# Other engine orders ahead of the eight steps of a graph network, and a last residual added in PSUM, on eight cores

## The edit

The orders of all engines until the eight steps are others. On TensorE the awake stages among the transposes grow, the flag that says whether the adjacency has a low part is read in a stage of its own (haslow) ahead of the first neighbour products, and the recurrence (sv), the powers (pw1) and q come behind the second layer's neighbour product. On ScalarE the copies follow, the tripling of x comes earlier and the rounding of the node vectors (nv) after the start of the steps. In the last layer a new stage (base) writes the residual's high and low part into PSUM by products with the identity, and the scatter adds to it; the statistics and the normalisation read PSUM. The last normalisation goes in two groups instead of three, shared by ScalarE and VectorE, and the output in three stores, one of them from ScalarE's queue.

```diff
@@ -31,28 +31,29 @@
 
 
 ORDER = {
-    "tensor": """awake.0.16 loop.0 z.0 bt.0 bt.1 awake.6.3 bt.2 z.1 bt.3 loop.1 n1hi.0 rrow chk n1hi.1 n1mid n1low v n1lo.0
-        n1lo.1 pw0 pair2.0 sv.6 pw1 pair2.1 sv.5 q.0 neigh2 sv.4 pw2 q.1 sv.3 q.2 awake.1.2 t1.0 sv.2 sv.1 g.0.0
-        t1.1 sv.0 g.0.1 hi.7 soft.0 g.1.0 lo.7 g.1.1 hi.6 lo.6 q.3 hi.5 soft.1 g.2.0 lo.5 g.2.1 hi.4 edges lo.4 q.4
-        turn hi.3 g.3.0 lo.3 g.3.1 hi.2 lo.2 weights hi.1 g.4.0 lo.1 g.4.1 picked hi.0 lo.0 awake.2.15 t2.0 l2.0
-        t2.1 l2.1 l2.2 l2.3 awake.3.16 score0 gather0 awake.4.2 gather qv.0 score qv.1 awake.4.6 spread turnsum
-        awake.3.3 share awake.5.1 wout awake.5.2 scatter""",
-    "scalar": """w1 xt.0 bh.0 bh.1 z.0 xt.1 bh.2 bt.0 bt.1 bt.2 rdiag bt.3 z.1 w2 mean rrow lowt v vc.1 sig h1.0.0 h1.0.1 pw0
-        h1.1.0 vc.2 sv.6 h1.1.1 pw1 vc.3 triple sv.5 z2 q.0 nv vc.4 sv.4 vc.5 vc.6 vc.7 vc.8 q.1 sv.3 rstd.0.0
-        norm.0.0 q.2 t1.0 sv.2 rstd.0.1 norm.0.1 sv.1 t1.1 sv.0 init soft.0 g.7 even.0 g.6 q.3 rowsum.0 g.5 soft.1
+    "tensor": """awake.0.16 loop.0 z.0 bt.0 awake.6.6 bt.1 awake.6.4 bt.2 z.1 bt.3 chk rrow loop.1 haslow n1hi.0 n1hi.1 n1mid
+        n1low n1lo.0 n1lo.1 v pair2.0 pw0 pair2.1 neigh2 pw1 q.0 sv.6 pw2 sv.5 q.1 awake.1.1 t1.0 sv.4 sv.3 g.0.0
+        sv.2 t1.1 q.2 sv.1 sv.0 g.0.1 hi.7 g.1.0 lo.7 g.1.1 soft.0 hi.6 lo.6 q.3 hi.5 soft.1 g.2.0 lo.5 g.2.1 hi.4
+        edges lo.4 q.4 turn hi.3 g.3.0 lo.3 g.3.1 hi.2 lo.2 weights hi.1 g.4.0 lo.1 g.4.1 picked hi.0 lo.0
+        awake.2.15 t2.0 l2.0 t2.1 l2.1 l2.2 l2.3 awake.3.16 score0 gather0 awake.4.2 gather qv.0 score qv.1
+        awake.4.6 spread turnsum awake.3.3 share base.0 base.1 wout base.2 base.3 awake.5.1 scatter""",
+    "scalar": """w1 xt.0 bh.0 bh.1 z.0 xt.1 bh.2 bt.0 bt.1 w2 bt.2 rdiag bt.3 z.1 mean rrow lowt triple v vc.1 sig h1.0.0
+        h1.0.1 h1.1.0 h1.1.1 pw0 z2 pw1 vc.2 q.0 sv.6 vc.3 vc.4 sv.5 rstd.0.0 norm.0.0 vc.5 vc.6 vc.7 vc.8 q.1 t1.0
+        sv.4 rstd.0.1 norm.0.1 sv.3 sv.2 t1.1 q.2 sv.1 sv.0 init nv g.7 soft.0 even.0 g.6 q.3 rowsum.0 g.5 soft.1
         edges g.4 even.1 q.4 rowsum.1 g.3 rowsum.2 rowsum.3 w_qv g.2 weights g.1 picked rstd.1.0 norm.1.0 t2.0
         rstd.1.1 norm.1.1 l2.0 t2.1 l2.1 l2.2 l2.3 rstd.2.0 norm.2.0.0 split3.0 norm.2.0.1 split3.1 rstd.2.1
-        split3.2 rstd.2.2 split3.3 gather.0 qv.0 gather.1 qv.1 exp expand wout rstd.3.0 norm.3.0 rstd.3.1 rstd.3.2""",
-    "vector": """r.0 r.1 same.0 r.2 z.0 r.3 bh.3 same.1 same.2 z.1 same.3 own.0 chk own.1 h1.0.0 h1.0.1 hlo.0.0 h1.1.0
+        split3.2 rstd.2.2 split3.3 gather.0 qv.0 gather.1 qv.1 exp expand wout rstd.3.0 norm.3.0 rstd.3.1 norm.3.1
+        store""",
+    "vector": """r.0 r.1 same.0 r.2 z.0 r.3 bh.3 same.1 same.2 same.3 chk z.1 own.0 own.1 h1.0.0 h1.0.1 hlo.0.0 h1.1.0
         hlo.0.1 h1.1.1 hlo.1.0 hlo.1.1 alpha order z2 neigh2.0 stats.0.0 chain.0.0 neigh2.1 norm.0.0 stats.0.1
-        chain.0.1 t1.0 norm.0.1 t1.1 rank.0 init t.7 soft.0 g.7 t.6 recip.0 g.6 t.5 rank.1 soft.1 g.5 t.4 recip.1
+        chain.0.1 t1.0 norm.0.1 t1.1 init rank.0 t.7 g.7 soft.0 t.6 recip.0 g.6 t.5 rank.1 soft.1 g.5 t.4 recip.1
         g.4 t.3 turn g.3 t.2 g.2 t.1 picked weights g.1 login t.0 last.0 stats.1.0 chain.1.0 last.1 norm.1.0
         stats.1.1 chain.1.1 t2.0 norm.1.1 l2.0 t2.1 l2s.0 l2.1 l2t.0 l2s.1 l2t.1 stats.2.0 chain.2.0 l2.2 shift.2.0
         l2s.2 l2.3 l2t.2 l2s.3 stats.2.1 l2t.3 chain.2.1 stats.2.2 chain.2.2 norm.2.1 split3.1 norm.2.2 split3.2
-        split3.3 gather.0 leaky gather.1 seg part.0 shares expand part.1 mix wout scatter.0 stats.3.0 chain.3.0
-        scatter.1 shift.3.0 stats.3.1 stats.3.2 chain.3.1 chain.3.2 norm.3.1 norm.3.2""",
+        split3.3 gather.0 leaky gather.1 seg part.0 shares expand part.1 mix wout stats.3.0 chain.3.0 stats.3.1
+        shift.3.0 chain.3.1 norm.3.0 shift.3.1 norm.3.1""",
     "gpsimd": """const const2 nodes w1 xt.0 const3 xt.1 wd fc w2 negn q.0 q.1 q.2 nv apad g.7 g.6 q.3 g.5 l2sum g.4 q.4 rows
-        g.3 onehot.0 g.2 onehot.1 g.1 weights onehot.2 onehot.3 split3.0 s1""",
+        g.3 onehot.0 g.2 onehot.1 g.1 weights onehot.2 onehot.3 s1 split3.0""",
 }
...
+        def normed(i, a, b):
+
+            if i == 3:
+                return ps[:, SCATTER_BANK[a], block_of(b)]
+            return (X if i == 0 else F)[:, a, b, :]
...
-        SV_BANK = (0, 0, 0, 6, 6, 4, 4)
+        SV_BANK = (0, 0, 0, 6, 6, 6, 6)
         L2_BANK = (4, 0, 4, 0), (6, 7, 2, 6)
...
         SCALAR_CHUNKS = {(0, 0): (2, 3), (0, 1): (6, 7), (1, 0): (2, 3), (1, 1): (6, 7), (2, 0): (0, 1, 2, 3), (2, 1): (),
-                         (2, 2): (), (3, 0): (0, 1, 2, 3), (3, 1): (), (3, 2): ()}
-
-        GROUPS = (((0, 1), (2, 3)),) * 2 + (((0, 1), (2,), (3,)),) * 2
+                         (2, 2): (), (3, 0): (0, 1), (3, 1): (4, 5)}
+
+        GROUPS = ((0, 1), (2, 3)), ((0, 1), (2, 3)), ((0, 1), (2,), (3,)), ((0, 1), (2, 3))
...
         AWAKE = ((0, "ones", 0), (2, "loop2", NB - 1), (4, "t.0", NB - 1), (3, "t2_lo.1", 1), (1, "l2_s.3", 0),
-                 (1, "shares", 0), (0, "bt.0", 0), (0, "conv2.1", 1))
+                 (4, "mix", 1), (0, "bt.0", 0), (0, "conv2.1", 1))
         QV_BANK = (6, 4)
...
                 sync.dma_start(dst, src).then_inc(loaded[what], 16)
-            for blocks in GROUPS[3]:
-                for a in blocks:
-                    normalized(sync, 3, a)
-                part = slice(blocks[0], blocks[-1] + 1)
-                sync.dma_start(out[:, part], X[:, part]).then_inc(y_stored, 16)
-            sync.wait_ge(y_stored, 16 * len(GROUPS[3]))
+            for a in (0, 1):
+                normalized(sync, 3, a)
+            sync.dma_start(out[:, 0:2], X[:, 0:2]).then_inc(y_stored, 16)
+            normalized(sync, 3, 3)
+            sync.dma_start(out[:, 3:4], X[:, 3:4]).then_inc(y_stored, 16)
+            sync.wait_ge(y_stored, 16 * 3)
...
                 G.tensor_scalar(CENTRE[:, :], ident[:, :], -1.0 / D, None, ALU.add)
+                G.tensor_copy(ident_r[:, :], ident[:, :])
                 G.tensor_scalar(ones_r[:, :], ident[:, :], 0.0, 1.0, ALU.mult, ALU.add)
...
                 ac.wait_ge(pe_done, pe["v2", 0])
-                copy(power[:, 1, :], ps[:, 5, 0:D]).then_inc(act_done, 1)
+                copy(power[:, 1, :], ps[:, 4, 0:D]).then_inc(act_done, 1)
...
                 ac.wait_ge(pe_done, pe["v4", 0])
-                copy(power[:, 2:4, :], nodes4(5)[:, 0:2, :]).then_inc(act_done, 1)
+                copy(power[:, 2:4, :], nodes4(4)[:, 0:2, :]).then_inc(act_done, 1)
...
             def norm(i, h, block=None):
-                src = X if i == 0 else F
                 ac.wait_ge(dve_done, dve[f"shift.{i}.{h}", 0])
...
                         continue
-                    ins = A.activation(X[:, a, b, :], src[:, a, b, :], ACT.Identity, bias=shift[:, c:c + 1],
+                    ins = A.activation(X[:, a, b, :], normed(i, a, b), ACT.Identity, bias=shift[:, c:c + 1],
                                        scale=rstds[:, c:c + 1])
...
+
+            def store():
+
+                normalized(ac, 3, 2)
+                ac.dma_start(out[:, 2:3], X[:, 2:3]).then_inc(y_stored, 16)
...
-                src = X if i == 0 else F
                 for a in GROUPS[i][h]:
-                    key = {0: (f"y0.{a // 2}", a % 2), 1: (f"last.{a // 2}", a % 2), 2: (f"l2_all.{a}", 0),
-                           3: (f"y3.{a // 2}", a % 2)}[i]
-                    dv.wait_ge(dve_done, dve[key])
+                    if i == 3:
+                        dv.wait_ge(pe_done, pe["scatter", a])
+                    else:
+                        dv.wait_ge(dve_done, dve[((f"y0.{a // 2}", a % 2), (f"last.{a // 2}", a % 2),
+                                                  (f"l2_all.{a}", 0))[i]])
                     for b in range(GB):
-                        ins = V.bn_stats(stats[:, a * GB + b, :], src[:, a, b, :])
+                        ins = V.bn_stats(stats[:, a * GB + b, :], normed(i, a, b))
                     done(ins)
...
-            def scatter(h):
-                for a in (2 * h, 2 * h + 1):
-                    dv.wait_ge(pe_done, pe["scatter", a])
-                    done(V.tensor_tensor(flat(F[:, a]), ps[:, SCATTER_BANK[a], 0:W], flat(X[:, a]), ALU.add))
-
...
...
-                pt.wait_ge(dve_done, dve["own.1", 0])
-                done(products(ps[:, 5, 0:D], [(power[:, 0, :], power[:, 0, :])]))
+                pt.wait_ge(dve_done, dve["own.0", 0])
+                done(products(ps[:, 4, 0:D], [(power[:, 0, :], power[:, 0, :])]))
...
                 pt.wait_ge(act_done, act["v2", 0])
-                done(products(ps[:, 5, 0:2 * D], [(power[:, 1, :], power[:, 0:2, :])]))
+                done(products(ps[:, 4, 0:2 * D], [(power[:, 1, :], power[:, 0:2, :])]))
...
                 if k == EULER_STEPS - 2:
-                    pt.wait_ge(dve_done, dve["own.0", 0])
+                    pt.wait_ge(dve_done, dve["loop2", NB - 1])
                     before = dt_diag[:, :]
...
```

(46 more changed lines are left out.)

## What the kernel has to compute

```python
def layernorm(x): m = mean(x, -1); return (x - m) / sqrt(var(x, -1) + 1e-5)

def L0(x, adj):                                  # two graph convolutions
    h = relu(x @ w1_loop + adj @ (x @ w1_neigh) + b1)
    h = relu(h @ w2_loop + adj @ (h @ w2_neigh) + b2)
    return (x + h) * 0.5
def L1(x, adj):                                  # eight Euler steps
    h = x @ fc_w.T + fc_b;  w_eff = w * clip(d, 0, 1) @ w.T
    for _ in range(8):
        f = sigmoid(alpha) * 0.5 * (adj @ h - h) + h @ w_eff - h + x
        h = h + f / 8
    return h
def L2(x, adj):                                  # concatenation, one product
    soft = softmax(relu(node_vec1 @ node_vec2), 1)
    outs = [x]
    for a in (adj, adj, soft): s = a.sum(1); outs += [x * s, x * s * s]
    return concat(outs) @ W + b
def L3(x, adj):                                  # attention over 256 edges
    q, v = heads(x @ W_lin.T), heads(x @ W_val.T)
    e = (leaky_relu(q[src] + q[dst], 0.2) * a).sum(-1) + log(adj[src, dst] + 1e-8)
    return segment_sum(segment_softmax(e, src) * v[dst], src) @ W_out.T
for L in (L0, L1, L2, L3): x = layernorm(x + L(x, adj))   # x is 16 x 512 x 128, adj 512 x 512
```

## Baseline

| what | value |
|---|---|
| time, median of 3 runs | 136.66 us |
| time of the profiled execution | 137.02 us |
| its span, slowest core (core 2) | 135.2 us |
| spans of the eight cores | 132.7 to 135.2 us |
| TensorE (PE) busy | 118.0 us (87%) |
| VectorE (DVE) busy | 99.3 us (73%) |
| ScalarE (ACT) busy | 69.1 us (51%) |
| GpSimd (POOL) busy | 56.5 us (42%) |
| chain that ended last | PE 70%, ACT 10%, DVE 9%, DMA 5%, issue 4% |

### Its profile

How to read it: one execution, slowest core, us unless ns; L and a number is a source line. 1 busy time by engine, 2 the same in 40 slices (tenths; PEclk the granted TensorE clock), 3 DMA queues, 4 the chain that set the end, 5 groups by cost and what they waited for, 6 DMA issues and landing times.

```text
span 135.2 us, 2504 instructions; the slowest of 8 cores (132.7 to 135.2 us)
## 1 busy us (share of the span) xinstructions
PE 118.0 (87%) x815; PEld 105.8 (78%) x815; DVE 99.3 (73%) x304; ACT 69.1 (51%) x196; POOL 56.5 (42%) x83
## 2 busy tenths in 40 slices
PE   4994998899986899999999999999899998789700
PEld 4984956799865899999999998999699865458500
DVE  0249444759988797799979779998868984685663
ACT  3428551688395818380858354070674953332170
POOL 7735032102039503371676899859930191000000
PEclk9998599999999999999999999999999999999995
DMA  5999800000000000000000210000000000000004
GB/s 133 153 292 320 276 11 5 0 2 7 0 0 0 5 0 0 7 0 0 7 0 0 95 65 0 0 0 5 0 2 0 7 0 0 0 0 0 0 0 155
DMA packets 2478, 5.23 MB, mean 39 GB/s; under 512 B 288, under 2 KB 928, under 8 KB 2464
## 3 DMA queue, kind: packets, MB, share of 16 engines
q1 hardware_dynamic: 2304, 4.53, 12.1%
q0 software_dynamic: 160, 0.52, 1.2%
HBM read 4.53 MB, written 0.52 MB: 37 GB/s over the span
## 4 chain that ended last, share of the span: by engine, by line
PE 70%; ACT 10%; DVE 9%; DMA 5%; issue 4%; SPq 1%; DVEq 0%
PE ps L1108 16%; PE ps L1288 13%; PE ps L1302 13%; PE ps L1339 9%; PE ps L1130 8%; DMA adj_sb<-in_adj 5%; PE ps L1434 3%; PE ps L1422 2%; ACT TH L516 2%; DVE X L868 2%; ACT X L701 2%; PE ps L1525 1%; ACT b_hi L516 1%; PE ps L1218 1%; DVE F L1090 1%
## 5 line engine op out<-in xcount | busy, mean ns | idle before, releaser
L431 POOL TENSOR_TENSOR gL<-g,gH 128x256 fp32r<-128x256 f32 x21 | 16.2, 801 | 16.7 <-ACT gH L516 16.6
L1288 PE MATMUL ps<-gH,BTH 128*128 128x256 f32 x128 | 17.0, 286 | 0.0
L1302 PE MATMUL ps<-gL,BTH 128*128 128x256 f32 x128 | 16.7, 283 | 0.0
L516 ACT ACTIVATE gH<-g 128x256 fp32r<-128x256 f32 x28 | 10.9, 415 | 10.2 <-DVE g L908 9.6
L1302 PEld LDWEIGHTS ps<-gL,BTH 128*128 128x128 f32 x128 | 16.0, 191 | 0.1
L1288 PEld LDWEIGHTS ps<-gH,BTH 128*128 128x128 f32 x128 | 15.9, 190 | 0.1
L908 DVE SCALAR_TENSOR_TENSOR g<-ps,cols,addend 128x256 f32<-128x256 f32 x28 | 12.1, 479 | 3.8 <-PE ps L1302 3.4
L902 DVE SCALAR_TENSOR_TENSOR addend<-g,cols,ps 128x256 f32<-128x256 f32 x32 | 13.1, 469 | 0.0
L1130 PE MATMUL ps<-BTH 128*128 128x512 f32 x47 | 12.5, 400 | 0.0
L1339 PE MATMUL ps<-QH,TH 128*128 128x256 f32 (+1 forms) x40 | 11.2, 280 | 0.5 <-ACT SV L516 0.5
L1339 PE MATMUL ps<-QL,TH 128*128 128x256 f32 (+1 forms) x40 | 11.1, 279 | 0.0
(11 more groups left out here) (261 smaller groups left out, 312.6 us busy)
## 6 DMA issues: line engine op xcount, KB each, us to landing
adj_sb<-in_adj SPq DMA_DIRECT2D x4, 256.0 KB, 6.9
x<-in_x SPq DMA_DIRECT2D x1, 512.0 KB, 9.7
nv<-in_nv_pack SPq DMA_DIRECT2D x1, 512.0 KB, 10.5
l_pack<-in_l_pack SPq DMA_DIRECT2D x1, 512.0 KB, 10.8
x_pack<-in_x_pack SPq DMA_DIRECT2D x1, 384.5 KB, 3.1
x_pack<-in_x_pack SPq DMA_DIRECT2D x1, 256.0 KB, 7.1
w_pack<-in_w_pack SPq DMA_DIRECT2D x1, 256.0 KB, 8.6
out_x<-X SPq DMA_DIRECT2D x1, 256.0 KB, 2.4
```

The costliest lines, as they stand in the source:

```text
L431: G.tensor_tensor(gL[new][:, a], g[new][:, a], raw(gH[new][:, a]), ALU.subtract).then_inc(pool_done, 1)
L516: return A.activation(out_, in_, ACT.Copy, **more)
L1288: T.matmul(wide(a), BTH[:, m, block_of(a)], z[:, m], start=m == 0 and a % 2 == 0, stop=False, skip_group_check=True)
L1302: last = T.matmul(wide(a), BTH[:, m, block_of(a)], zl[:, m], start=False, stop=a % 2 == 1 and m == NB - 1, skip_group_check=True)
```

## Expected

It took engine handovers to bound the start, gapless TensorE the eight steps, and a VectorE, ScalarE and store chain the tail. Gains of 1.0 + 0.8 + 1.4 = 3.2 us off 136.66 gave about 133.4 us, range 131.3 to 136.4.

## On the chip

New time over old: 1.0458, so slower.

The changed kernel took 142.4 us (median of 4 runs, 142.2 to 142.83) against 136.57 us for the kernel before: 1.0458 times its time, 95% interval 1.035 to 1.0566. It is slower by 4.6%. The ratio compares the means of the fast executions only: one of the 4 of the kernel before, 174.35 us, and two of the changed kernel's are left out. The profiled execution has a span of 140.4 us on its slowest core, 135.2 us before.

A forecast was written before the change was run, and what follows sets the result against it.

The forecast's parts named there:

- the sum: Whole kernel: start 1.0, first normalisation 0.8 and tail 1.4 us, together 3.2 us off 136.66 us.
- The steps keep TensorE busy without a gap: Eight steps, from about 46.9 us: TensorE has no gap, so whatever the start gains or loses passes to the end.
- GpSimd's pass moved away frees about 1 us of the normalisation: First normalisation, second group: moving GpSimd's 4.04 us off it frees about 1 us, counted as 0.8 for the recurrence.
- Seven more keep-awake products cost some 1.9 us: Start, between the transposes: keep-awake products grow from 3 to 10, costing some 1.9 us, part at the lower clock.
- The early flag (0.54 us) and the recurrence moved behind the neighbour product (about 2.5 us): Start, up to the second layer's neighbour product: these savings, against the keep-awake products' cost, net about 1 us earlier.
- The tail gains 1.4 us: Last layer: identity products replace VectorE's two additions (0.76, 0.72 us), two groups save a logarithm and exponential; 1.4 us together.
- The way to end slower, 139.5 us: Keep-awake products delay transposes 2.5 us, first step awaits recurrence (1 us), GpSimd delays first softmax; about 139.5 us.

## Looking back

### Why the prediction was wrong

I forecast 133.4 us and it took 142.4. The main cause of the slowdown lies in the first two of the eight steps, a place for which the sum had no term: the stretch from the first to the third step grew from 11.7 to 15.7 us. With the softmax and the edges' ranking there put back to where they were before, the node vectors' rounding moved far ahead, and start and tail left changed, the stretch took 11.7 us again on all eight cores and the kernel 138.6 us (1.017 times the kernel before, where the whole change is at 1.046). The second cause is the keep-awake products, those with no use but to keep TensorE at work: with them alone put back the kernel took 138.9 us (1.022 times).

- *The steps keep TensorE busy without a gap, so that every gain of the start is passed on.* This step failed, and it is the largest miss: +4.0 us where the sum had nothing. It was true of the kernel before and was taken as a property of the steps. The change moved three things into the first step: GpSimd's pass of 4.1 us over the node vectors, the ranking of the edges directly ahead of VectorE's first addend, and the softmax behind the first step's results. TensorE then waited 2.3 us for the addend, and on four cores its clock fell behind the wait (16 products took 3.5 us instead of 2.1). Taken off one after the other, the pass with the fallen clock was 1.6 us, the ranking 1.2 us, the softmax's late place 1.2 us. These orders alone, in the kernel before, made it 139.1 us (1.025 times). I had the softmax in the slow case only, as something that eats the tail's 1.4 us.
- *GpSimd's pass moved away frees about 1 us of the normalisation, of which 0.2 us goes back because the recurrence must be done in time.* The first half was right: with only the first step's orders changed the stretch ahead of the first step was 0.95 us shorter. But it was priced without asking what the pass would meet at its new place. It met the ranking: two of its operations (perm_ends) took 1.68 us, and 0.74 us with the pass cut to 1.05 us. The 0.2 us for the recurrence was mis-sized: run there, it made the stretch from the second layer's neighbour product to the first step 2.3 us longer than with the normalisation freed and the recurrence in its old place (17.5 against 15.3 us).
- *Seven more keep-awake products cost some 1.9 us.* They cost 3.1 us at the start of the first neighbour product, in the median of the cores. The term was below its own row: three products in 1.44 us, partly at the lower clock, make 3.4 us for seven. At the full clock they cost 2.0 us. The prediction named the lower clock but gave it no time of its own: in the new order they stand behind a wait of 1.84 us in one piece, the second transpose no longer in it, and on five of eight cores they cost 3.6 us.
- *The early flag (0.54 us) and the recurrence moved behind the neighbour product (about 2.5 us) bring the second layer's neighbour product forward.* This held nearly: with the keep-awake products as before, that product started at 26.1 us against 28.8. But 2.3 of these 2.7 us went back in the next stretch, as said. With the keep-awake products as changed, it started 0.5 us later than before and not 1 us earlier.
- *The tail gains 1.4 us.* From the scatter to the end it did (8.2 against 9.6 us). From the shares to the end 1.0 us was left in the median, and nothing on the three slowest cores, of which the slowest is the one timed: there the clock was low over the shares' products (12.8 to 12.9 us, 12.4 to 12.8 before). The last layer's part alone took the kernel from 135.66 to 135.26 us (ratio 0.9951, interval 0.9909 to 0.9993). Why the clock falls there on some cores stays open.
- *The way to end slower, 139.5 us.* It named three places that did cost time, keep-awake products, recurrence and softmax, and slower by over 2% was given a chance of 0.09. It was short by 3 us: it had neither the ranking nor the clock that falls behind the wait.

The accounts close on the medians of the cores' spans: keep-awake products +3.1, rest of the start up to the second layer's neighbour product -2.6, from there to the first step +1.3, the first two steps +4.0, later steps +0.3, tail -1.0: together +5.1 us, which is 138.5 less 133.4.

### What to carry to other kernels

- Work that is moved off one critical stretch is to be priced where it lands: list what each engine does there, what stands directly behind it in that engine's order, and what the full engine waits for next. "This engine is always busy" is a fact of the old order.
- An operation with slack is harmless only where nothing that others wait for stands behind it in time. VectorE's ranking of 1.2 us cost nothing ahead of its first work on the steps (init) and 1.2 us between that and the addend that TensorE waits for.
- Products that keep TensorE awake are to be checked in the trace for the gap ahead of them. Here they stood behind the wait, the useful transposes moved behind them: the gap in one piece grew from 1.40 to 1.84 us, the clock fell on 24 of 32 cores instead of 2 of 32, and the products delayed the transposes. Whether such products placed ahead of the gap hold the clock was not run.

### What the runs showed of the hardware

While GpSimd runs a subtraction of two SBUF tensors, some operations of VectorE take longer by about what is left of it, and others are untouched. The four perm_ends (VectorE's operations on the edges' ranking) of the kernel after, core 4 (duration in ns: least, median, greatest), and GpSimd's three operations:

```profile
L983 DVE TENSOR_SCALAR perm_ends<-node_row,rank,ends_col x4: 409/414/1356, 48.8 to 66.4; 128x256 fp32r<-128x256 f32 x4
```

```profile
L504 POOL TENSOR_TENSOR nv_r<-nv,nv_r x3: 1264/1292/1402, 49.0 to 51.8; 32x512 fp32r<-32x512 f32 x2, 64x512 fp32r<-64x512 f32 x1
```

One perm_ends took 1.36 us instead of 0.41, about as much more as is left of one of GpSimd's operations. In the kernel with the pass moved far ahead of the steps, X<-F,X, with two inputs in SBUF, took 1.89 us for two under the pass and 0.75 us for the two behind it. The addend, with one input in SBUF and one in PSUM, took 1.64 us for four under the pass and 1.65 in the kernel with the pass cut short. The Trainium skill, "SBUF — State Buffer", section "SBUF: two separate sides", says that VectorE in a two-port mode, or with two SBUF inputs against a GpSimd operation that reads SBUF, shares a port pair with GpSimd, and that whichever starts first holds it for the whole instruction while the other "fully blocks". The durations of X<-F,X and of the addend agree; that perm_ends, with one tensor input, runs in such a mode is not shown by the trace, only that it was held up.

The granted clock is not the same on all cores of one execution. After the same wait of 2.3 us in the first step it fell on four cores of eight, and this parts the stretch from the first to the third step into 15.0 to 15.1 us on the one kind and 16.4 us on the other. As the slowest core is timed, a wait that puts the clock down on some of the cores counts in full.
